# Two places kept through three stages, and a new order and cut of attention's small work

**Trace summary.** How to read it: one execution, slowest core, us unless ns; L and a number is a source line. 1 busy time by engine, 2 the same in 40 slices (tenths; PEclk the granted TensorE clock), 3 DMA queues, 4 the chain that set the end, 5 groups by cost and what they waited for, 6 DMA issues and landing times. The chain is left out here.

```text
span 2629.3 us, 57161 instructions
## 1 busy us (share of the span) xinstructions
PE 2535.7 (96%) x22246; PEld 2152.7 (82%) x22246; DVE 1714.7 (65%) x4484; ACT 1372.1 (52%) x2448; POOL 700.6 (27%) x488
## 2 busy tenths in 40 slices
PE   8999599999999999999999999999599999999998
PEld 6888488888888888888888888888588888888887
DVE  8888677777777777777777777776431731723613
ACT  2100266666666666666666666666243443434432
POOL 5767624314404404413422431400000000000000
PEclk9999799999999999999999999999899999999999
DMA  6766512212212212221221220211444544445444
GB/s 205 216 208 202 195 34 88 86 32 90 84 39 82 86 66 63 76 71 58 87 86 34 88 86 32 90 36 34 183 175 146 183 170 159 177 161 203 142 147 150
DMA packets 144177, 298.73 MB, mean 114 GB/s; under 512 B 20132, under 2 KB 63524, under 8 KB 135976
## 3 DMA queue, kind: packets, MB, share of 16 engines
q1 hardware_dynamic: 130760, 276.78, 30.7%
q10 hardware_dynamic: 13152, 18.26, 2.7%
HBM read 198.50 MB, written 96.47 MB: 112 GB/s over the span
## 5 line engine op out<-in xcount | busy, mean ns | idle before, releaser
L789 ACT ACTIVATE long_pt<-ps_ring 128x512 f32<-128x512 f32 (+1 forms) x448 | 242.7, 573 | 463.8 <-PE ps_ring L930 462.8
L842 DVE CUSTOM_DVE_ANT_0 long_rows<-ps_ring,bias,row_min 128x512 f32<-128x512 f32 (+3 forms) x640 | 398.3, 668 | 83.2 <-PE ps_ring L919 83.2
L780 ACT ACTIVATE long_rows<-long_rows,row_min 128x1152 f32<-128x1152 f32 (+7 forms) x256 | 414.8, 1631 | 8.5 <-DVE row_min L842 8.5
L930 PE MATMUL ps_ring<-ident,long_rows 128*128 128x128 f32 x3200 | 413.2, 277 | 2.2 <-ACT long_rows L780 1.6
L963 PE MATMUL ps_v<-long_pt,v 128*64 128x128 f32 x6400 | 405.7, 277 | 0.0
L963 PEld LDWEIGHTS ps_v<-long_pt,v 128*64 128x64 f32 x6400 | 344.1, 137 | 73.6 <-issue 64.7
L930 PEld LDWEIGHTS ps_ring<-ident,long_rows 128*128 128x128 f32 x3200 | 344.1, 140 | 54.8 <-issue 53.0
L872 DVE COPY long_pt<-ps_ring 128x512 f32<-128x512 f32 (+1 forms) x448 | 258.8, 602 | 110.8 <-PE ps_ring L930 110.5
L919 PE MATMUL ps_ring<-k_hi,q_hi 64*128 64x512 f32 (+2 forms) x1280 | 262.7, 405 | 25.9 <-DVE k_lo L827 25.1
L750 POOL CAST piece_hi<-piece 128x512 fp32r<-128x512 f32 x48 | 29.5, 614 | 965.6 <-DVE lo_max L878 514.2
L842 DVE CUSTOM_DVE_ANT_0 long_rows<-ps_ring,bias 128x512 f32<-128x512 f32 x256 | 166.7, 688 | 148.6 <-PE ps_ring L919 148.6
(11 more groups left out here) (128 smaller groups left out, 4800.0 us busy)
## 6 DMA issues: line engine op xcount, KB each, us to landing
slab_hi<-slab_scratch SPq DMA_DIRECT2D x100, 512.0 KB, 3.6
slab_lo<-slab_scratch SPq DMA_DIRECT2D x100, 512.0 KB, 4.5
qk_scratch<-turned_qk SPq DMA_DIRECT2D x256, 64.0 KB, 2.2
qk_scratch<-turned_qk ACTq DMA_DIRECT2D x256, 64.0 KB, 2.3
v_scratch<-v_rows SPq DMA_DIRECT2D x16, 1024.0 KB, 4.7
v<-v_scratch SPq DMA_DIRECT2D x16, 1024.0 KB, 6.2
attn_scratch<-o_turned SPq DMA_DIRECT2D x256, 64.0 KB, 1.6
hb_lo<-attn_scratch SPq DMA_DIRECT2D x16, 1024.0 KB, 10.1
```

Of the source, the lines that this page charges most:

```text
L780: act.activation(r, r, ACT.Exp, bias=row_min[:, t, head, last:last + 1], scale=-1.0, accum_out=row_sum[:, kind, head:head + 1]).then_inc(e ...
L789: act.activation(pt[kind][:, head, k0:k0 + k, :], ps[:, bank(e), 0:k * P].rearrange("p (k c) -> p k c", k=k), ACT.Copy).then_inc(out_by_ac ...
L842: dve.tensor_tensor_reduce(rows_of(step, kind)[:, head, k0:k0 + w], ps[:, bank(("s", unit, head)), 0:w], bias[:, of_pair(step) % 2, head, ...
L930: last = pe.transpose(ps[:, bank(e), j * P:(j + 1) * P], rows_of(step, kind)[:, head, (k0 + j) * P:(k0 + j + 1) * P], ident[:])
```

**Old kernel.**

| | before |
|---|---|
| median of 3 runs | 2629.46 us |
| the profiled execution's own time / its span | 2631.2 / 2629.3 us |
| TensorE busy (PE) | 2535.7 us, 96% |
| VectorE / ScalarE / GpSimd busy | 1714.7 / 1372.1 / 700.6 us |
| granted TensorE clock, 280 to 290 / 290 to 306 us | 0.64 / 0.50 of full speed |
| granted TensorE clock, 330 to 1835 us | 1.00 |
| TensorE busy, 280 to 300 us and 1850 to 1866.6 us | 0 us |
| DMA, 1850 to 1858 us | 411 GB/s |
| first instruction of attention / first matmul there | 285.6 / 304.0 us |
| first instruction of the last stage / first slab product | 1844.2 / 1866.6 us |

**Computes.**

```python
qkv = einsum('bsd,dhf->bshf', x, w_qkv) + b_qkv          # rotary embedding on q and k
scores = einsum('bhqd,bhkd->bhqk', q, k) / sqrt(192)      # + ALiBi slopes, causal mask
attn = einsum('bhqk,bhkd->bhqd', softmax(scores), v)
x = layernorm(x + einsum('bshd,hdm->bsm', attn, w_out) + b_out)
h = silu(x @ w1.T * s1) * (x @ w2.T * s2)
h = gelu(gelu(h @ h1.T * s_h1) @ h2.T * s_h2)
x = layernorm(x + h @ w3.T * s3)
```

**Change tried.** Two tensors, `low` and `high` (32 KB a partition each), and attention's four small tables are now allocated outside the stages. In `project` they hold split weights, in `attention` q and k, in `feed_forward` slabs and the low attention part. The first pair's q and k and the tables are loaded within `project`; the first chunk's attention rows and four slabs within `attention`'s last pair. The first pair is split in another order. A tile whose last unit would have 128 keys gets units of 384 and 256 keys at its end. VectorE's reciprocals come ahead of the normalisation and of the last copies. In the last stage the first output projection comes ahead of the branch on `rows_with_lo`. The rotary tables are loaded by chunk.

```diff
 def score_units(t):
-    return [(k0, min(BANK, width(t) - k0)) for k0 in range(0, width(t), BANK)]
+    units = [(k0, min(BANK, width(t) - k0)) for k0 in range(0, width(t), BANK)]
+    if len(units) > 1 and units[-1][1] == P:
+        k0 = units[-2][0]
+        units[-2:] = [(k0, 3 * P), (k0 + 3 * P, 2 * P)]
+    return units
...
# project, SyncE
-            load_tables(1, slice(4, NT))
...
+                    if i == 1 and c + 1 < TC:
+                        load_tables(c + 1)
+                    if c == 1 and i == 0:
+                        for dst, src in ((rel, "rel"), (mask, "mask"), (slopes, "slopes")):
+                            sp.dma_start(dst[:], ins[src]).then_inc(first_loaded, 16)
+                    if c == TC + 1 and i == 0:
+                        for slot in range(3):
+                            sp.wait_ge(qk_stored[slot], 16 * stores_of_slot(slot, TC * UNITS))
+                        for x in range(2):
+                            sp.dma_start(low[:, 0, x, :].bitcast(F32), qk_dram[0, x]).then_inc(first_loaded, 16)
...
# attention
-        q_hi, q_lo = sb("q_hi", [P, 2, S], F32R), sb("q_lo", [P, 2, S], F32R)
-        k_hi, k_lo = sb("k_hi", [P, 2, S], F32R), sb("k_lo", [P, 2, S], F32R)
+        q_hi, k_hi = high[:, :, 0, :], high[:, :, 1, :]
+        q_lo, k_lo = low[:, :, 0, :], low[:, :, 1, :]
...
# attention, SyncE
+            def load_next(m):
+                sp.dma_start(low[:, m].rearrange("p a s -> p (a s)").bitcast(F32), attn_dram[0, m]) \
+                    .then_inc(next_loaded[m], 16)
+                for j in range(2):
+                    slab = 2 * m + j
+                    for i in range(2):
+                        at = (2 * j + i) * SLAB
+                        sp.dma_start(high[:, m].rearrange("p a s -> p (a s)")[:, at:at + SLAB].bitcast(F32),
+                                     slab_dram[i, slab]).then_inc(next_loaded[m], 16)
...
-            for i, (lo, hi) in enumerate(FIRST_RANGES):
-                for x, dst in enumerate((q_lo, k_lo)):
-                    sp.dma_start(dst[:, 0, lo:hi].bitcast(F32), qk_dram[0, x, :, lo:hi]).then_inc(first_loaded[i], 16)
-                if i == 0:
-                    load_v(0)
+            load_v(0)
...
-                        if n + 1 < ALL_PAIRS:
+                        if n + 1 == ALL_PAIRS:
+                            sp.wait_ge(biased, n * 2 * PAIR_UNITS)
...
+                            load_next(0)
+                        else:
...
                 if steps(step - 1):
                     store(step - 1)
+                if step == ALL_STEPS - 1:
+                    sp.wait_ge(biased, 2 * STEP_UNITS * ALL_STEPS)
+                    load_next(1)
+            for m in range(2):
+                sp.wait_ge(next_loaded[m], 5 * 16)
...
# attention, ScalarE
-            for i, (lo, hi) in enumerate(FIRST_RANGES):
-                act.wait_ge(first_loaded[i], 32)
-                act.activation(q_hi[:, 0, lo:hi], q_lo[:, 0, lo:hi].bitcast(F32), ACT.Copy)
-                act.activation(k_hi[:, 0, lo:hi], k_lo[:, 0, lo:hi].bitcast(F32), ACT.Copy).then_inc(first_high, 1)
+            for i, (lo, hi) in enumerate(FIRST_KEYS):
+                act.activation(k_hi[:, 0, lo:hi], k_lo[:, 0, lo:hi].bitcast(F32), ACT.Copy)
+                for qlo, qhi in FIRST_QUERIES[i]:
+                    last = act.activation(q_hi[:, 0, qlo:qhi], q_lo[:, 0, qlo:qhi].bitcast(F32), ACT.Copy)
+                last.then_inc(first_high, 1)
+                if i == 0:
+                    at = slice(S - hi, S - lo)
+                    act.activation(bias[:, 0, 1, at], rel[:, at], ACT.Copy, scale=slopes[:, 1:2]).then_inc(first_bias, 1)
...
# attention, VectorE
                 if steps(step + 1):
                     add_bias(step + 1, 1)
+                if steps(step):
+                    invert(step)
                 if steps(step - 1):
                     norm(step - 1)
                 if steps(step):
                     evacuate(step, 1, 0)
-                    invert(step)
                     evacuate(step, 1, 1)
...
# feed_forward, SyncE
-            for half in range(HALVES):
-                load_attn(sp, 0, half)
-                load_slab(half)
             load_x(0)
-            for s in range(2, SLOTS):
-                load_slab(s)
...
# feed_forward, TensorE
-            pe.wait_ge(flag_step, 2)
-            pe.matmul(ps_m[0:1, 0, 0:1], has_lo[:], ones[:], start=True, stop=True).then_inc(flag_step, 1)
-            pe.wait_ge(consts_loaded, 16 * n_consts)
+            out_projection(0, True)
             pe.wait_ge(flag_step, 4)
             with_lo = pe.value_load(rows_with_lo[0:1, 0:1])
             with pe.If(with_lo < 1):
                 for c in range(CHUNKS):
-                    chunk(c, False)
+                    layers(c, False)
+                    if c + 1 < CHUNKS:
+                        out_projection(c + 1)
```

More of the change, by code:

```diff
@@ L116, with project @@
 DVE_SUM = list(itertools.accumulate((not by_act(e) for e in TURNS), initial=0))
-FIRST_RANGES = [(0, 1280), (1280, 1536), (1536, 2048)]
-def project(nc, ins, qk_dram, v_dram):
+FIRST_KEYS = [(0, 1280), (1280, 1536), (1536, 2048)]
+FIRST_QUERIES = [[(768, 1280)], [(512, 768), (1280, 1536)], [(0, 512), (1536, 2048)]]
+FIRST_STEPS = [2, 4, 8]
+def project(nc, ins, qk_dram, v_dram, low, high, tables_in):
     ctx = ExitStack()
@@ L133, in sem, with flat @@
             return ctx.enter_context(nc.semaphore(name))
+        def flat(x, first, size):
+            return x[:].rearrange("p m a s -> p (m a s)")[:, first:first + size]
         w_raw = sb("w_raw", [P, PAIRS, KD, PAIR_COLS])
[L137 to L140, removed]
+        rel, mask, slopes, ident = tables_in
+        w_hi, w_lo = (flat(high, i * QUADS * 4 * KD * P, QUADS * 4 * KD * P)
+                      .rearrange("p (q x e k c) -> p q x e k c", q=QUADS, x=2, e=2, k=KD) for i in range(2))
+        wv_hi, wv_lo = (low[:, 1, i, :].rearrange("p (k c) -> p k c", k=KD) for i in range(2))
         x_raw = sb("x_raw", [P, 2, KD, BANK])
@@ L251, in load_x, with load_tables @@
                     .then_inc(x_loaded[c % 2], 16)
-            def load_tables(i, tiles):
-                sp.dma_start(cos_n[:, tiles, :], ins["cos"][:, tiles, :]).then_inc(table_loaded[i], 16)
-                sp.dma_start(sin_n[:, tiles, :], ins["sin"][:, tiles, :]).then_inc(table_loaded[i], 16)
+            def load_tables(c):
+                if c:
+                    sp.wait_ge(reps_ready, c)
+                tiles = slice(4 * c, 4 * c + 4)
+                for dst, src in ((cos_n, ins["cos"]), (sin_n, ins["sin"][:, :, HALF:DH])):
+                    sp.dma_start(dst[:], src[:, tiles, :]).then_inc(table_loaded[c > 0], 16)
             def load_w(p):
@@ L361, in repeat @@
                 else:
-                    act.wait_ge(table_loaded[1], 32)
+                    act.wait_ge(table_loaded[1], 32 * c)
                     act.wait_ge(grouped, done(("t", c - 1, 1)))
-                tiles = slice(4 * c, 4 * c + 4)
-                act.activation(reps[:, 0], cos_n[:, tiles, :].rearrange("p t (a d) -> p t a d", a=1)
+                act.activation(reps[:, 0], cos_n[:].rearrange("p t (a d) -> p t a d", a=1)
                                .to_broadcast([P, 4, 4, HALF]), ACT.Copy)
-                act.activation(reps[:, 1], sin_n[:, tiles, HALF:DH].rearrange("p t (a d) -> p t a d", a=1)
+                act.activation(reps[:, 1], sin_n[:].rearrange("p t (a d) -> p t a d", a=1)
                                .to_broadcast([P, 4, 4, HALF]), ACT.Copy).then_inc(reps_ready, 1)
@@ L386, in _ @@
                 for i in range(UNITS):
-                    if i == 1 and c + 1 < TC:
+                    if i == 3 and c + 1 < TC:
                         repeat(c + 1)
@@ L530, in _, with attention @@
                 last.then_inc(grouped, 1)
-def attention(nc, ins, qk_dram, v_dram, attn_dram, slab_dram, lo_max):
+def attention(nc, ins, qk_dram, v_dram, attn_dram, slab_dram, lo_max, low, high, tables_in):
     ctx = ExitStack()
@@ L592, in attention @@
         stored = [sem(f"stored_{i}") for i in range(2)]
-        n_consts = 4
+        next_loaded = [sem(f"next_loaded_{i}") for i in range(2)]
         PAIR_UNITS = STEP_UNITS * STEPS
@@ L676, in _ @@
                         load_piece(n, 0)
-                        if n + 1 < ALL_PAIRS:
+                        if n + 1 == ALL_PAIRS:
+                            sp.wait_ge(biased, n * 2 * PAIR_UNITS)
+                            for i in range(2):
+                                sp.wait_ge(stored[i], 16 * PAIRS * STEPS)
+                            sp.wait_ge(piece_stored, 32 * PIECES * 4)
+                            load_next(0)
+                        else:
                             if n:
@@ L710, in first_pair @@
             def first_pair():
[L712 to L715, removed]
+                pool.wait_ge(first_ready, 3)
+                for i, (lo, hi) in enumerate(FIRST_KEYS[1:], 1):
```

(140 more changed lines are left out.)

43 lines of the change are left out of this document (16 added, 27 removed).

**Forecast.** TensorE, busy for 96% of the span, was taken to bound the kernel. Savings of 12.7 + 10 + 8 + 11 = 42 us, less 1 us for a branch, gave 2588 us, with 2577 to 2601 in 8 cases of 10.

**After the run.** The kernel now needs 0.85% less time.

The changed kernel takes 2607.97 us (median of 4 runs, 2606.21 to 2608.45) against 2629.69 us before (now the median of 4): a ratio of 0.9915, 95% interval 0.9900 to 0.9929. It is 21.7 us faster, half of the 41.5 us forecast, and outside the range. Its profiled execution took 2606.21 us, with a span of 2604.4.

A forecast was written before the change was run, and what follows sets the result against it.

The forecast's parts named there:

- First seam: Between projection and attention: with operands and tables present, TensorE starts near 291.3 us, not 304.0, 12.7 us earlier.
- Second seam: Between attention and last stage: last 4 MB land near 1849 us, TensorE starts near 1855, not 1866.6; counted 10 us.
- Reciprocals ahead of copies: In attention's steps: most of the 13.7 us that transposes wait for spread reciprocals goes; counted 11 us saved.
- The feared blocking of VectorE: In attention: VectorE waits for the last exponential; at 0.6 us in each of 128 steps, 77 us lost, about 2676 us.
- Units of 384 and 256 keys: Attention's three passes: 128 columns fewer save 0.057 us each; over three tiles a pair and 16 pairs, 8 us.
- A branch moved into running work: In the last stage: a branch that moves into running work costs 1 us, taken off the sum saved.
- The stage opens at 285.6 us: Start of attention: taken to open at 285.6 us, as before the change, with TensorE then starting near 291.3.

**Why the prediction was right about attention and wrong about the time.**

The main cause of the measured outcome: in the profiled executions the change saves 44.3 us at the two seams and inside attention, where 42 were forecast, gives 1.2 back in the last stage, and loses 18.2 us in the projection, which the forecast had taken as unchanged. 24.9 us remain in the spans of these executions, 21.7 in the medians (2629.69 to 2607.97 us).

- **First seam (projection to attention), forecast -12.7 us: right.** With operands and tables already loaded, the first score follows the stage's opening by 5.3 us where it took 18.4: -13.1.
- **Second seam (attention to the last stage), forecast -10: right.** The last 4 MB, issued after the last but one store, hold the stage's opening back (9.7 us after the last weighing of v begins, before 3.3), and the first product then comes 4.9 us after the opening, before 22.4. Together -11.2.
- **Reciprocals ahead of copies, forecast -11: near in sum, and partly by luck.** With the old order put back the kernel took 2620.78 us, 12.8 more; the wait of the transposes for the spread reciprocals is 12.3 us in 37 waits with the old order and 2.5 in 8 with the new. The forecast took the price of that wait from the list, 13.7 us. By the starts of the matmuls it was worth about 20 us, and 5.9 were lost again where the next scores now wait for VectorE's later copies, a term that the forecast's sum did not have. The feared blocking of VectorE did not come: it waited for the last exponential once, for 2.0 us, at the very end of attention.
- **Units of 384 and 256 keys, forecast -8: mis-sized.** The columns are saved (with the old units the score passes take 7.8 us longer, start to start), but with the old units put back attention from first score to last weighing took only 2.3 to 5.7 us more, and the kernel 2.4, which is not clear of the scatter. TensorE's waits for the long exponentials are 6.1 us with the new units, 1.8 with the old.
- **A branch moved into running work, forecast +1: right.** The last stage, from its first product on, is 1.2 us longer.
- **"The stage opens at 285.6 us": this step failed.** Attention opened at 303.8. The forecast weighed what the projection hands on and what is loaded in it, but put at nothing what making room did to the projection's own work. Two separate causes were shown, each by putting it back.

The first is the order of ScalarE's work. The rotary tables are now loaded by chunk, and the copies that spread them were moved from a chunk's second unit to its fourth, behind the stores of the third unit and the split of x (an edit that the shortened diff does not show). They ran at 38.2 us, and TensorE stood still for 6.6 us with every later unit waiting. The granted clock then fell to 0.91 and 0.92 of full speed for 20 to 40 and 40 to 60 us. With the copies at the second unit again the kernel takes 2600.93 us, 7.0 less, and attention opens at 294.0 us, where three executions with the late copies had it at 300.2 to 306.2.

The second is placement in SBUF. With the split weights inside the shared tensors, the tiles of x lie 192 bytes off a multiple of 512 from them; before they lay at a whole multiple. The projection's matmuls then follow one another by 0.2325 us and not 0.2267, 6.7 us over 1,152 of them. A pad of 320 bytes in the changed kernel brought the old pace back (mean 389 and not 396 ns) and took 2.9 us off the kernel; a pad of 192 bytes in the kernel before, alone, brought the new pace and cost 7.7 us. The Trainium skill, "SBUF — State Buffer", section "Who interferes with whom", gives TensorE two independent read ports, shared with no other engine. No run here shows the ports; whoever reads from that sentence that placement cannot matter is set right by the measured pace, 389 against 396 ns.

With both undone the kernel took 2597.10 us, 10.9 less than the changed one, and attention opened at 290.4: in these executions 13.4 of the 18.2 us are accounted for by the two, with a scatter of some 3 us. The other 4.7 were not isolated. In that run TensorE still waits 3.1 us for tables that land late in the second chunk, and the clock of 60 to 80 us is 0.91. Its median still lies 9.1 us above the forecast.

What stays open is why 192 bytes change the pace, and whether it is the distance between weights and x, the address of x alone, or that of a tensor behind x: both pads changed all of these.

**What to carry to other kernels.**

When memory is shared across stages to load earlier, price the stage that gives up the memory as well as the one that gets it: list what had to be loaded in smaller parts, and on which queue and behind which work each part now stands. Moving one small copy two units later in an engine's order cost 7.0 us here, more than half of what a seam gave (13.1). A stage whose products did not change can still lose time by where its operands come to lie: compare the mean time of one matmul before and after. Work taken off the busiest engine counts only until the next engine's finish; measure it by putting it back alone. A wait in the list can be worth more than the list says (12.3 us listed, about 20 by the starts of the matmuls), so price it from start to start.

**What the runs showed of the hardware.**

Matmuls of 512 f32r columns, with a 128-column weight load each, ran at a start-to-start pace of 0.2267 or 0.2325 us at the same granted clock of 1.00, and unused bytes between tensors alone turned one pace into the other: 192 of them cost the kernel before 7.7 us (ratio 1.0029, 1.0018 to 1.0041).

In the changed kernel a stretch in which TensorE stood still for 6.6 us has a granted clock of 0.91 and the next 0.92, with 0.50, 1.2 GHz, from 39 to 42 us. With the copies at the second unit again, TensorE stood still for 2.2 us between 60 and 80 us and the clock was 1.00 there; with both losses undone, for 3.1 us, and it was 0.91. Transfers of 4 MB at the end of attention moved 377 to 420 GB/s from 1824 to 1834 us.
